# Moving the last batch's router work one shared tile later, with the choice of experts ahead of VectorE's gating

### What does this kernel compute?

```
x = layernorm(x + attention(x))              # 8 batches of 512 tokens, width 256, 16 heads of 16, causal
scores = x @ gate_w.T                        # 16 experts
probs  = softmax(scores);  idx = top6(probs + gate_b);  weights = probs[idx]
y  = sum over the 6 chosen e of  w_e * (silu(x@W1_e.T + b1_e) * (x@W3_e.T + b3_e)) @ W2_e.T + b2_e   # hidden 176
z  = (silu(x@ws1.T + bs1) * (x@ws3.T + bs3)) @ ws2.T + bs2          # the shared expert, hidden 352
x  = layernorm(x + y + z)
```

### Which lines change?

The stages x, r and d of the last batch and the steps that belong to them (normalize, softmax, store, rank, tables) go one tile later. On VectorE the last three parts of the router (the choice of experts) now stand before hide of tile 10; they stood at the end of tile 9, behind hide, low and the split of a weight piece. In tiles 6 and 9 the epilogue's step is issued straight behind low, ahead of the token and weight splits; in all others it stays at the end. Weight piece 7 goes from tile 4 to tile 3, piece 12 from tile 16 to 17. The buffers x1T_late get an address ahead of the final buffers instead of behind them.

```diff
-EPILOGUE_AT = {2: ("t0", "t1"), 4: ("p0", "p1"), 6: ("x0", "x1"), 8: ("r",), 10: ("d",)}
-NORMALIZE_TILE, SOFTMAX_TILE, STORE_X1_TILE, RANK_TILE = 5, 9, 8, 10
+EPILOGUE_AT = {2: ("t0", "t1"), 4: ("p0", "p1"), 7: ("x0", "x1"), 9: ("r",), 11: ("d",)}
+NORMALIZE_TILE, SOFTMAX_TILE, STORE_X1_TILE, RANK_TILE = 6, 10, 9, 11
-TABLE_TILES = (11, 12, 14)
+TABLE_TILES = (12, 13, 15)
-W_ITEM_AT = {2: 6, 4: 7, 6: 8, 9: 9, 12: 10, 14: 11, 16: 12, 18: 13, 20: 14}
+W_ITEM_AT = {2: 6, 3: 7, 6: 8, 9: 9, 12: 10, 14: 11, 17: 12, 18: 13, 20: 14}
...
+        x1T_late = [sb(f"x1T_late{n}", [P, KD, HT_TOK]) for n in range(HALVES - HC1 - 1)]
         fin_x = ...
         fin_z = ...
         fin_y = ...
-        x1T_late = [sb(f"x1T_late{n}", [P, KD, HT_TOK]) for n in range(HALVES - HC1 - 1)]
...
 # VectorE, epilogue(t)
-                if t == SOFTMAX_TILE:
-                    for part in range(2, 5):
-                        route(LAST, LAST % 2, epilogue_fill("r"), part)
...
 # VectorE, the loop over the shared tiles
+                if T == SOFTMAX_TILE:
+                    for part in range(2, 5):
+                        route(LAST, LAST % 2, epilogue_fill("r"), part)
                 hide(T)
                 if T >= 1:
                     low(T - 1)
+                if T in (NORMALIZE_TILE, SOFTMAX_TILE - 1):
+                    epilogue(T)
                 if split_x1_of(T) is not None:
                     low_x1(split_x1_of(T))
                 if T in W_ITEM_AT:
                     split_w(W_ITEM_AT[T])
                 if T >= 5 and (T - 5) % ST == 0:
                     shared_out((T - 5) // ST)
-                epilogue(T)
+                if T not in (NORMALIZE_TILE, SOFTMAX_TILE - 1):
+                    epilogue(T)
```

### What does the profiler show before the change?

How to read it: one execution, slowest core, us unless ns; L and a number is a source line. 1 busy time by engine, 2 the same in 40 slices (tenths; PEclk the granted TensorE clock), 3 DMA queues, 4 the chain that set the end, 5 groups by cost and what they waited for, 6 DMA issues and landing times.

```text
span 1079.2 us, 28015 instructions
## 1 busy us (share of the span) xinstructions
PE 993.5 (92%) x7534; PEld 792.8 (73%) x7535; DVE 812.5 (75%) x2622; ACT 735.7 (68%) x1859; POOL 753.5 (70%) x677
## 2 busy tenths in 40 slices
PE   8999999999999999888898999999999999999982
PEld 4546555555565654457888899999999999999871
DVE  8786878788888887757866677777777777777596
ACT  4567676666667665665445578888888888888545
POOL 4234458888888888877653677777777777777576
PEclk9899999999999999999999999999999999999986
DMA  6634254655555555457678878778787887888793
GB/s 184 179 104 119 71 158 139 190 154 182 156 178 166 171 154 190 142 193 237 199 239 223 209 127 132 133 132 133 130 136 130 135 133 132 134 135 174 191 383 129
DMA packets 134405, 176.28 MB, mean 163 GB/s; under 512 B 19328, under 2 KB 111536, under 8 KB 134064
## 3 DMA queue, kind: packets, MB, share of 16 engines
q1 hardware_dynamic: 88016, 105.83, 33.0%
q0 software_dynamic: 39024, 54.29, 28.6%
q10 hardware_dynamic: 7280, 15.11, 4.4%
HBM read 73.68 MB, written 78.17 MB: 141 GB/s over the span
## 4 chain that ended last, share of the span: by engine, by line
PE 59%; DVE 16%; issue 8%; POOL 6%; ACT 6%; DMA 4%; ACTq 0%; POOLq 0%; SPq 0%; DVEq 0%
PE psum L1105 14%; PE psum L829 10%; PE psum L874 5%; PE psum L1132 5%; PE psum L862 4%; PE psum L843 4%; DVE rowmax L1608 4%; PE psum L1135 3%; PE psum L1088 3%; ACT probs L1228 2%; DMA z_d<-y_sb,tokens 2%; POOL x_d L2235 2%; PE psum L1118 2%; PE psum L849 2%; POOL z_d L2235 2%
## 5 line engine op out<-in xcount | busy, mean ns | idle before, releaser
L1228 ACT ACTIVATE probs<-psum 128x512 f32<-128x512 f32 (+2 forms) x384 | 186.4, 530 | 116.5 <-PE psum L862 113.8
L1608 DVE TENSOR_REDUCE rowmax<-psum 128x1 f32<-128x512 f32 (+3 forms) x352 | 211.8, 632 | 52.8 <-PE psum L849 50.5
L2163 POOL DMA_INDIRECT xs_d<-x1p,index x192 | 206.2, 1074 | 56.4 <-issue 38.5
L1105 PE MATMUL psum<-we_hi_lo,xb_hi 128*128 x828 | 207.3, 332 | 0.2 <-issue 0.2
L2235 POOL DMA_INDIRECT x_d<-y_sb,tokens x69 | 108.3, 1570 | 53.7 <-issue 31.0
L1958 DVE TENSOR_TENSOR hb<-psum,hb 128x176 f32<-128x176 f32 x207 | 70.6, 341 | 98.9 <-ACT hb L1405 95.5
L2075 POOL TENSOR_SCALAR_AFFINE_SELECT probs<-probs 128x512 f32<-128x512 f32 x128 | 87.6, 684 | 77.4 <-ACT probs L1228 75.2
L1105 PEld LDWEIGHTS psum<-we_hi_lo,xb_hi 128*128 128x128 f32 x828 | 137.9, 189 | 2.3 <-issue 0.3
L2235 POOL DMA_INDIRECT z_d<-y_sb,tokens x69 | 108.0, 1565 | 40.8 <-issue 25.4
L843 PE MATMUL psum<-stack_k,stack_q 96*128 96x256 bf16 (+3 forms) x512 | 128.6, 309 | 8.2 <-DVE rowmax L1608 2.5
L1105 PE MATMUL psum<-we_hi_lo,xb_lo 128*128 x414 | 134.1, 324 | 0.0
(11 more groups left out here) (227 smaller groups left out, 2594.9 us busy)
## 6 DMA issues: line engine op xcount, KB each, us to landing
xb<-xs_d SPq DMA_DIRECT2D x207, 138.0 KB
stack_q<-q_h SPq DMA_DIRECT2D x48, 128.0 KB
stack_k<-k_h SPq DMA_DIRECT2D x45, 128.0 KB
w_raw<-in_we SPq DMA_DIRECT2D x9, 608.0 KB, 4.5
xT_raw<-in_xT SPq DMA_DIRECT2D x9, 512.0 KB, 4.5
stack_q<-q_m SPq DMA_DIRECT2D x32, 128.0 KB
stack_k<-k_m SPq DMA_DIRECT2D x32, 128.0 KB
x_res<-in_x SPq DMA_DIRECT2D x8, 512.0 KB, 4.3
```

The source lines that it names most:

```text
L1105: last = nc.tensor.matmul(uv, (xb_hi, xb_lo)[a][k % 2][:, d, :], w_flat[:, bass.ds(at + b * W_COLS + d * UP, UP)], start=False, stop=d == ...
L1228: nc.scalar.activation(probs[kt][:, heads[0]:heads[0] + n, :], st[f % ST_BANKS][:, 0:n * width].rearrange("p (h t) -> p h t", h=n), ACT.Ex ...
L1608: nc.vector.reduce_max(rowmax[gpar][:, heads[0]:heads[0] + n, qt], src, AX.X).then_inc(sm_free, 1)
L2163: nc.gpsimd.indirect_dma_start(out=xs_d[:, :], out_offset=bass.IndirectOffsetOnAxis(ap=index[tp][:, n:n + 1], axis=0), in_=x1p[tp][:, n // ...
```

### How long did it take before?

| | us |
|---|---|
| median of three runs | 1080.83 |
| the profiled execution, its own time | 1080.94 |
| its span | 1079.2 |
| TensorE busy | 993.5 (92%) |
| VectorE busy | 812.5 (75%) |
| ScalarE busy | 735.7 (68%) |
| GpSimd busy | 753.5 (70%) |

### Faster or slower?

Change in run time: -0.31%.

| | kernel before | kernel after |
|---|---|---|
| median, us | 1078.71 (19 runs, 1074.66 to 1081.47) | 1075.35 (19 runs, 1069.44 to 1080.28) |
| ratio | | 0.9969, 95% interval 0.9956 to 0.9983 |
| the profiled execution, its own time | 1080.94 | 1070.28 |
| its span | 1079.2 | 1068.5 |

The change is faster by 0.3%, 3.4 us.

What follows compares the result with a forecast made beforehand. TensorE sets the pace in the shared tiles, held again and again by VectorE between tiles 6 and 17. Savings of 2.5 us in two parts (1.5, about 1), 1.4 and half a us, some 4.4, less 0.6, gave 3.8 and 1077.0 us, range 1073.0 to 1080.8.

Steps and rivals of the forecast that it cites:

- faster by over 0.3%: Whole kernel: the outcome class given chance 0.58, beside 0.34 for within 0.3% and 0.08 for slower.
- The transposes no longer wait: Transposes of the normalized rows, a tile later: their 1.51 us wait for VectorE goes, saving 1.5 us plus about 1 us.
- The 3.8 us wait of the ranks turns into about 2.4 us: Down product of tile 9 waits about 2.4 us instead of the ranks' 3.8; slow up product stays; saves 1.4 us.
- Together some 4.4 us ahead at tile 11: Shared tiles up to tile 11: savings on transposes, ranks and half a us of small waits come to some 4.4 us.
- small waits: Shared tiles up to tile 11: half a us saved besides the waits of transposes and ranks.
- Against it 0.6 us: Table steps meet a weight split in tile 12, and piece 12 later delays piece 14's load: 0.6 us taken off.
- its case for a slower kernel: Piece 14 comes two us later, crowded tiles 12 to 15 give new waits, time about 1083; slower had chance 0.08.
- The blocks start earlier and keep it: Expert blocks, as scatters gated by tiles follow: they start 3.8 us earlier and keep that.

### Why was the prediction right, and where its steps were off?

The prediction gave 1077.0 us against 1080.83, 0.35% faster; measured are 1075.35 against 1078.71, 0.31%. The three runs it started from had a median 2.1 us above that of the 19. The result lies at the very edge of "faster by over 0.3%", and its interval, 0.17 to 0.44%, reaches to both sides. The main cause is the one it named: TensorE waits less for VectorE between the shared tiles. Its idle time there fell from 10.5 to 7.0 us, 3.5 us by one profile of each kernel, for the 3.4 us between the medians. With the normalizing and the transposes put back a tile earlier the changed kernel had no gain left over the kernel before (ratio 1.0002, 0.9986 to 1.0017), while this step alone, added to the kernel before, gave 0.9975 (0.9958 to 0.9992).

Point by point:

- *The transposes no longer wait: 1.5 us, and 1 us from slow products behind them.* Right, and the second term a little small. The wait of 1.51 us went to nothing, the eight transposes from 1.94 to 1.03 us, and the up product behind them from 2.39 to 1.67: 1.6 us by the clock.
- *The 3.8 us wait of the ranks turns into about 2.4 us ahead of the down product of tile 9, and the slow up product stays.* Right: 2.14 us, and 2.78 us for the slow product. That saves 1.7 us, where the prediction had 1.4. The way there was right too: before, ScalarE loaded a table, did the exponential and loaded a table again ahead of the silu of tile 9, and VectorE idled 2.11 us for it; after, gating and low of that tile are done first. In the timeline of ScalarE of the kernel before:

```profile
505.42 1.28 ACT L1309 ACT_TABLE_LOAD   x1 [0.78 <-issue]
506.95 0.26 ACT L1309 ACTIVATE expo<-logits 128x64 f32<-128x64 f32 x1 [0.25 <-DVE logits L1703]
507.23 1.28 ACT L1379 ACT_TABLE_LOAD   x1
...
508.52 0.48 ACT L1379 ACTIVATE hidden<-psum,bias 128x256 f32<-128x256 f32 x1
```

  The Trainium skill, page "ScalarE: Activation LUTs", section "What ACT_TABLE_LOAD costs", gives 1283 ns for a load, which the two rows of 1.28 us bear out, and a drain of about 1380 ns with each switch, which they don't: the second load starts 0.02 us after the exponential ends (506.95 + 0.26 to 507.23) and the silu 0.01 us after the load. The measurement decides: a switch here cost 1.3 us.
- *Together some 4.4 us ahead at tile 11.* Too small. The up product of tile 13 starts at 520.51 us before and at 514.54 after, 6.0 us apart, of which 0.4 were there at the last attention product (475.94 and 475.58): 5.6 us. Besides the two terms above, small waits of 0.61 and 0.32 us went, where I had put half a us for them.
- *Against it 0.6 us for the crowded tile 12 and for piece 12 a tile later.* This is the step that failed, a term of the sum that was sized too small. Tile 12 cost nothing: behind it the waits at tiles 11 to 16, 2.5 us before, are 1.2 us after, and the up product of tile 19 is 7.2 us apart (537.49 and 530.25). Piece 12 cost more than the whole term: by the up product of tile 23 the lead has fallen from 7.2 to 4.8 us (548.19 and 543.37). The load of piece 14 goes out when VectorE has made the low part of piece 12, and that came 2.2 us later, counted from the up product of tile 17. The load takes 7.2 us, and the split of piece 14 and the down product of tile 20 wait for it, before as after. So nothing takes the 2.2 us back. ScalarE, which issues the load, also stood 1.94 us, of which 0.38 reached VectorE. With piece 12 alone back in tile 16 the changed kernel took 1071.92 us (6 runs), ratio 0.9937 (0.9914 to 0.9960) against 0.9969 (0.9956 to 0.9983): 3.4 us by the point values, with intervals that just overlap, and 2.0 us by TensorE's waits (7.0 to 5.0). The prediction had these two us, but in its case for a slower kernel and not in its sum.
- *The blocks start earlier and keep it.* Right: the blocks from the 25th on took 379.5 to 380.3 us in all eight profiles.

The two errors have opposite signs, which is in part luck: at tile 19 the lead is 6.8 us by the profiles where the prediction had 4.4, and 2.4 us of it are lost by tile 23 where it had 0.6. That leaves 4.4 us. The pair of profiles shows 5.9 us at the blocks, because the kernel before falls to half clock right behind, at 548 us; with nothing but two buffers' addresses exchanged it did not, with the same order of instructions.

How much of the median gain is the clock and how much the waits was not separated by a run. In the shared tiles of the two profiles there are three spells at half clock (granted clock 0.50) before and one after. The mean granted clock of all runs gives a hint: 0.9787 over 52 further runs of the kernel before, 0.9791 over the 19 of the kernel after. By these means the clock would make 0.4 us of the gain, an estimate (0.0004 of 1077 us) with an uncertainty of the same size, and the mean also counts the rest of the program. With piece 12 back the mean is 0.981, so part of the 3.4 us there may be clock.

What stays open: the router, choice and ranks a tile later bring little on top of the transposes by the medians (0.9969 with all, 0.9975 with the transposes alone), since by the waits the piece 12 that was moved with them takes away a good part of what they give. Their own worth, with piece 7, is only had by difference: 0.9975 to the 0.9937 of the kernel with piece 12 back, some 4 us, with intervals that just overlap; TensorE's waits fall from 9.3 to 5.0 us between the two. The choice ahead of the gating is worth 1.5 us by the waits and can't be told from nothing by the times (0.9986, 0.9969 to 1.0003, with it behind). Piece 7 a tile earlier can't be told from nothing either. With both pieces back the kernel took 1073.02 us (0.9957, 0.9943 to 0.9970), with piece 12 alone back 1071.92. A wait of 0.62 us at tile 4 comes back with piece 7, but TensorE's waits are 5.2 and 5.0 us in all.

### What carries over to other kernels?

Where several engines share a tile in program order, put a chain of small steps so that the waiting engine has a whole tile of its own work ahead of the result, and check which wait takes its place. When pieces are moved to make room, look at every transfer that is issued in program order behind a semaphore. A load whose buffer is freed by a moved step goes out later by the whole move, and here the tile that needs it was already waiting for it. The engine that issues it stands as well. A single profile of each kernel can differ by three times the effect; cut the timelines at fixed points, so that the stretch that the change touches is compared by itself.

### What did the runs show of the hardware?

- The same order of instructions does not get the same clock. Before the spell at 548 us TensorE had waited 1.81 us, and the up product then took 2.64 us instead of 1.60; after a wait of 1.50 us at the same place with only buffer addresses exchanged it stayed at 2.4 GHz. With the choice behind the gating TensorE waited 2.54 us and the clock stayed up; with it ahead it waited 2.14 us and the next up product took 2.78 us. The length of a wait alone did not tell whether the clock fell.
- In the first 24 blocks a half-clock spell showed as 1.0 to 2.6 us more of TensorE's busy time (50.9 to 51.7 us with one, 49.1 to 49.9 without) in the eight profiles. Three of the four spells began 0.6 to 1.8 us behind a wait of 1.9 to 2.4 us; after a wait of 2.1 us at the same place, in the kernel with only the buffer addresses exchanged, none began. With TensorE's waits of 1.1 to 3.4 us there, for adds into the token rows among other things, it makes the spread of 50.2 to 55.0 us that no change explains.
